# The Mamba scan adds its outputs into the residual by adding transfers from GpSimd; the second normalization reads one tensor

### What does this kernel compute?

```python
x = _L0_conv_ref(x, ...)                 # gated convolution and attention
t = _to_tokens(x)
t = t + _L1_attn_ref(_ln_t(t), ...)      # h_f + h_b, two Mamba scans, one on reversed tokens
t = t + _L1_ffn_ref(_ln_t(t), ...)       # spectral unit
x = _from_tokens(t, x)

def _ln_t(v, eps=1e-5):
    m = jnp.mean(v, axis=-1, keepdims=True)
    s = jnp.var(v, axis=-1, keepdims=True)
    return (v - m) / jnp.sqrt(s + eps)

# in _L1_attn_ref
h_f = _mamba3(x, fwd...)
h_b = _mamba3(x[:, ::-1, :], bwd...)[:, ::-1, :]
return h_f + h_b
```

### What was edited?

Each output tile of the scan is added into the residual tensor by a transfer with `accum_op=ALU.add`, issued by GpSimd in the next half-step; before it issues, GpSimd waits until the transfer of the half-step before has landed. ScalarE issues no stores there. The second normalization loads one tensor and stores no sum; the last stage reads the residual from the same tensor.

```diff
-def layer_norm(nc, sems, name, addends, total, out, c_mean):
+def layer_norm(nc, sems, name, src, out, c_mean):
...
                         sp.wait_ge(centred, i * (2 * G) + (k + 1) * G)
-                        if total is not None:
-                            sp.wait_ge(sum_stored[k], i * 16 + 16)
-                        for a in range(na):
-                            sp.dma_start(flat(x[:, k, a]), views[a][:, i * 2 + k, :]).then_inc(loaded[k], 16)
+                        sp.dma_start(flat(x[:, k]), src_v[:, i * 2 + k, :]).then_inc(loaded[k], 16)
...
-                    for a in range(1, na):
-                        for t in range(G):
-                            if a > 1:
-                                v.wait_ge(summed, (i * 2 + k) * ((na - 1) * G) + (a - 2) * G + t + 1)
-                            v.tensor_tensor(x[:, k, 0, t], x[:, k, 0, t], x[:, k, a, t], ALU.add
-                                            ).then_inc(summed, 1)
...
-                        if total is not None:
-                            act.dma_start(tot_v[:, i * 2 + k, :], flat(x[:, k, 0])).then_inc(sum_stored[k], 16)
...
@@ mamba_scan, gpsimd @@
+                def add_total(it, d, t, S, first):
+
+                    S["ob"].now(pool, it, 1)
+                    if not first:
+                        pool.wait_ge(landed, it * 32 + 16 * d)
+                        pool.sem_inc(D[1 - d]["sig"]["taken"].sem, 1)
+                    hold(pool, passed_pool)
+                    pool.dma_start(tv[:, :, chunk(it, d), :], t["ob"][:], accum_op=ALU.add).then_inc(landed, 16)
+
-                def half(front, back, coming):
+                def half(front, back, coming, last, first=False):
                     if coming:
                         run(copy_in, coming)
                     if back:
                         run(decayed_state, back)
+                    if last:
+                        run(add_total, last, first)
+                    if back:
                         run(gates, back)
                     if front:
                         run(halo, front)
...
-                halves(pool, half)
+                half(None, None, (0, 0), None)
+                half((0, 0), None, (0, 1), None)
+                half((0, 1), (0, 0), (1, 0), None)
+                half((1, 0), (0, 1), (1, 1), (0, 0), True)
+                with pool.Fori(0, NCH - 3) as it:
+                    half((it + 1, 1), (it + 1, 0), (it + 2, 0), (it, 1))
+                    half((it + 2, 0), (it + 1, 1), (it + 2, 1), (it + 1, 0))
...
+                run(add_total, (NCH - 1, 1), False)
+                pool.wait_ge(landed, 32 * NCH)
@@ mamba_scan, scalar @@
                 def result(it, d, t, S):
                     S["omm"].now(act, it, 1)
-                    S["stored"].before(act, it, 16)
+                    S["taken"].before(act, it, 1)
                     dst = t["ob"][:] if d == 0 else t["ob"][:, :, ::-1]
                     act.activation(dst, t["D"][:].rearrange("p (b n) -> p b n", b=B), ACT.Copy).then_inc(S["ob"].sem, 1)
-                    S["ob"].now(act, it, 1)
-                    act.dma_start(ov[d][:, :, chunk(it, d), :], t["ob"][:]).then_inc(S["stored"].sem, 16)
@@ program @@
-    layer_norm(nc, sems, "ln2", [t0, hf, hb], t1, hn2, g["c_mean"])
-    spectral(nc, sems, g, hn2, t1, out)
+    layer_norm(nc, sems, "ln2", tok, hn2, g["c_mean"])
+    spectral(nc, sems, g, hn2, tok, out)
```

More of the change, by code:

```diff
@@ L86, in release @@
     sems.clear()
-def layer_norm(nc, sems, name, addends, total, out, c_mean):
+def layer_norm(nc, sems, name, src, out, c_mean):
     s = Scope(nc, sems, name)
-    na = len(addends)
     G, ITER = 4, TILES // 8
@@ L98, in layer_norm @@
         eps = s.sb("eps", [P, 1])
-        x = s.sb("x", [P, 2, na, G, BANK])
+        x = s.sb("x", [P, 2, G, BANK])
         xc = s.sb("xc", [P, 2, G, BANK])
@@ L105, in layer_norm @@
         var = s.ps("var", [P, G, BANK])
-        loaded, stored, sum_stored = ([s.sem(f"{n}{k}") for k in range(2)] for n in ("loaded", "stored", "sum_stored"))
-        w_in, summed, mean_done, centred, squared, var_done, logged, rooted, normed, eps_set = (
-            s.sem(n) for n in ("w_in", "summed", "mean_done", "centred", "squared", "var_done", "logged", "rooted",
+        loaded, stored = ([s.sem(f"{n}{k}") for k in range(2)] for n in ("loaded", "stored"))
+        w_in, mean_done, centred, squared, var_done, logged, rooted, normed, eps_set = (
+            s.sem(n) for n in ("w_in", "mean_done", "centred", "squared", "var_done", "logged", "rooted",
                                "normed", "eps_set"))
-        views = [a.rearrange("p (t n) -> p t n", n=G * BANK) for a in addends]
-        out_v = out.rearrange("p (t n) -> p t n", n=G * BANK)
-        tot_v = total.rearrange("p (t n) -> p t n", n=G * BANK) if total is not None else None
+        src_v, out_v = (a.rearrange("p (t n) -> p t n", n=G * BANK) for a in (src, out))
         flat = lambda ap: ap.rearrange("p g n -> p (g n)")
@@ L134, in centre @@
                 def centre(i, k):
-                    v.wait_ge(loaded[k], i * (16 * na) + 16 * na)
-                    for a in range(1, na):
-                        for t in range(G):
-                            if a > 1:
-                                v.wait_ge(summed, (i * 2 + k) * ((na - 1) * G) + (a - 2) * G + t + 1)
-                            v.tensor_tensor(x[:, k, 0, t], x[:, k, 0, t], x[:, k, a, t], ALU.add
-                                            ).then_inc(summed, 1)
+                    v.wait_ge(loaded[k], i * 16 + 16)
                     for t in range(G):
                         v.wait_ge(mean_done, (i * 2 + k) * G + t + 1)
-                        v.tensor_tensor(xc[:, k, t], x[:, k, 0, t], mean[:, t], ALU.subtract).then_inc(centred, 1)
+                        v.tensor_tensor(xc[:, k, t], x[:, k, t], mean[:, t], ALU.subtract).then_inc(centred, 1)
                 def scale(i, k):
@@ L168, in _ @@
                     for k in range(2):
-                        pe.wait_ge(loaded[k], i * (16 * na) + 16 * na)
+                        pe.wait_ge(loaded[k], i * 16 + 16)
                         for t in range(G):
-                            if na > 1:
-                                pe.wait_ge(summed, (i * 2 + k) * ((na - 1) * G) + (na - 2) * G + t + 1)
                             pe.wait_ge(centred, (i * 2 + k) * G + t + 1 + G)
-                            pe.matmul(mean[:, t], mean_w[:], x[:, k, 0, t], start=True, stop=True
+                            pe.matmul(mean[:, t], mean_w[:], x[:, k, t], start=True, stop=True
                                       ).then_inc(mean_done, 1)
@@ L183, in _ @@
                     act.sem_inc(stored[k], 16)
-                    act.sem_inc(sum_stored[k], 16)
                 act.wait_ge(eps_set, 1)
@@ L204, in _ @@
                     act.wait_ge(stored[k], 16 * (ITER + 1))
-                    if total is not None:
-                        act.wait_ge(sum_stored[k], 16 * (ITER + 1))
 PW = IMG + 2
@@ L840, in mamba_constants, with mamba @@
             "c_causal": np.tile(np.where(r[:, None] > r[None, :], MASK1, 0.0).astype(np.float32), (1, NH))}
-def mamba(nc, sems, g, hn, outs):
+def mamba(nc, sems, g, hn, total):
     s = Scope(nc, sems, "mb")
@@ L851, in mamba @@
         mamba_steps(nc, sems, g, hn, step)
-        mamba_scan(nc, sems, g, hn, step, outs)
+        mamba_scan(nc, sems, g, hn, step, total)
 def mamba_steps(nc, sems, g, hn, st):
@@ L995, in _, with mamba_scan @@
                              ).then_inc(row_low, 1)
-def mamba_scan(nc, sems, g, hn, st, outs):
+def mamba_scan(nc, sems, g, hn, st, total):
     s = Scope(nc, sems, "mm")
@@ L1004, in mamba_scan @@
                gmm=1, w=4, xtmm=2, btmm=1, bt=1, xd=2, xdd=2, yomm=2, ydmm=2, y=2, yadd=2, gate=2, stmm=2, stmp=1,
-               st=2, sq=4, rs1=1, rs=1, yn=4, ytmm=2, yta=2, omm=1, ob=1, stored=16)
-    FROM = dict(scalar="evac thz lexp th bt sq yn yta ob stored", vector="taps zs silu w xd y yadd st",
-                tensor="proj zmm lmm gmm xtmm btmm yomm ydmm stmm ytmm omm", gpsimd="xc halo xdd gate stmp rs1 rs",
+               st=2, sq=4, rs1=1, rs=1, yn=4, ytmm=2, yta=2, omm=1, ob=1, taken=1)
+    FROM = dict(scalar="evac thz lexp th bt sq yn yta ob", vector="taps zs silu w xd y yadd st",
+                tensor="proj zmm lmm gmm xtmm btmm yomm ydmm stmm ytmm omm", gpsimd="xc halo xdd gate stmp rs1 rs taken",
                 sync="xin rin")
@@ L1036, in mamba_scan @@
             D.append(t)
-        w_in, ready, passed_sp, passed_pool, passed_pe = (
-            s.sem(n) for n in ("w_in", "ready", "passed_sp", "passed_pool", "passed_pe"))
+        w_in, ready, passed_sp, passed_pool, passed_pe, landed = (
+            s.sem(n) for n in ("w_in", "ready", "passed_sp", "passed_pool", "passed_pe", "landed"))
         hv = hn.rearrange("p (b c n) -> p b c n", b=B, n=CH)
-        ov = [o.rearrange("p (b c n) -> p b c n", b=B, n=CH) for o in outs]
```

(24 more changed lines are left out.)

### What does the profiler show before the change?

One profiled execution on the slowest core, in us unless ns is written; L12 is line 12 of the kernel. 1 busy time (PEld: TensorE's weight loads), 2 busy tenths in 40 slices (PEclk: granted clock), 3 DMA queues, 4 the chain that ended last, 5 costly groups with the idle time before them and its releaser, 6 DMA issues. The chain is left out here.

```text
span 5107.3 us, 111249 instructions
## 1 busy us (share of the span) xinstructions
PE 4393.9 (86%) x41797; PEld 3086.1 (60%) x41980; DVE 2820.4 (55%) x4166; ACT 2335.4 (46%) x5018; POOL 983.5 (19%) x902
## 2 busy tenths in 40 slices
PE   7999967888866699999999996415999999999979
PEld 6777732222225477777777774213878787878865
DVE  2111056665421588888888885422655555555634
ACT  1111013554553477777777774402545444444520
POOL 2110012102000344444444441010000000000000
PEclk9999967998986799999999997657989899888979
DMA  1000011111123100000000003777333333233368
GB/s 51 29 33 16 10 43 50 38 38 50 50 84 125 30 26 28 28 26 27 28 28 28 28 24 148 268 112 217 78 82 82 82 75 89 73 87 76 87 142 234
DMA packets 350732, 364.06 MB, mean 71 GB/s; under 512 B 162160, under 2 KB 297456, under 8 KB 336432
## 3 DMA queue, kind: packets, MB, share of 16 engines
q1 hardware_dynamic: 290896, 236.78, 17.0%
q0 software_dynamic: 12480, 55.32, 4.4%
q10 hardware_dynamic: 47040, 67.12, 3.6%
HBM read 214.85 MB, written 139.98 MB: 69 GB/s over the span
## 5 line engine op out<-in xcount | busy, mean ns | idle before, releaser
L2159 DVE COPY cv_gm<-cv_pf 128x512 f32<-128x512 f32 x1024 | 664.6, 686 | 418.3 <-PE cv_pf L2079 417.6
L2195 ACT ACTIVATE cv_gm<-cv_pf 128x512 f32<-128x512 f32 x1024 | 562.9, 597 | 505.6 <-PE cv_pf L2079 504.7
L2079 PE MATMUL cv_pf<-cv_ph,st_mt 64*128 64x128 f32 x8192 | 620.1, 295 | 41.9 <-issue 41.7
L2079 PEld LDWEIGHTS cv_pf<-cv_ph,st_mt 64*128 64x128 f32 x8192 | 547.0, 204 | 158.2 <-issue 91.6
L2100 PE MATMUL cv_py<-cv_gm,cv_ux 128*32 128x128 f32 x16384 | 610.8, 292 | 12.3 <-issue 10.8
L1465 DVE SCALAR_TENSOR_TENSOR mm_acc<-mm_raw,mm_cw,mm_acc 128x512 f32<-128x512 f32 x576 | 488.2, 890 | 76.3 <-ACT mm_acc L1366 71.5
L2100 PEld LDWEIGHTS cv_py<-cv_gm,cv_ux 128*32 128x32 f32 x16384 | 451.8, 116 | 65.0 <-issue 21.0
L714 ACT ACTIVATE att_e<-att_sc 128x512 f32<-128x512 f32 (+1 forms) x576 | 303.9, 559 | 331.7 <-PE att_sc L601 176.2
L794 DVE TENSOR_REDUCE att_mp<-att_pu 128x1 f32<-128x512 f32 (+2 forms) x576 | 344.5, 640 | 166.4 <-PE att_pu L688 78.6
L2040 POOL DMA_DIRECT2D y_prod<-cv_yp x64 | 56.7, 887 | 1459.8 <-DVE cv_yp L2167 1459.8
L688 PE MATMUL att_pu<-att_ks,att_qs 128*128 128x512 bf16 (+3 forms) x541 | 222.7, 422 | 69.4 <-DVE att_mp L794 57.8
(11 more groups left out here) (263 smaller groups left out, 7971.0 us busy)
## 6 DMA issues: line engine op xcount, KB each, us to landing
y_prod<-cv_yp POOLq DMA_DIRECT2D x64, 512.0 KB, 4.0
cv_yr<-y_prod SPq DMA_DIRECT2D x256, 128.0 KB, 3.2
ln_x<-t SPq DMA_DIRECT2D x16, 1024.0 KB, 4.8
hn<-ln_y ACTq DMA_DIRECT2D x16, 1024.0 KB, 4.6
mm_xin<-hn SPq DMA_DIRECT2D x64, 256.0 KB, 3.1
u<-dft_uo SPq DMA_DIRECT2D x16, 1024.0 KB, 4.6
cv_u<-u SPq DMA_DIRECT2D x128, 128.0 KB, 3.0
z_hat<-cv_zo SPq DMA_DIRECT2D x64, 256.0 KB, 3.6
```

The lines of the kernel that those rows point to most:

```text
L2079: mm = pe.matmul(pf[:, n % 2, r, x * P:(x + 1) * P], mt[rows, par, half, 4 * n + x, :], ph[rows, k, par * P:(par + 1) * P], start=True, st ...
L2159: copy(gm[:, unit % 2, :, e0:e0 + 4], pf[:, n % 2, side].rearrange("p (x n) -> p n x", x=4)).then_inc(ready, 1)
L2195: evicting(act, lambda dst, src: act.activation(dst, src, ACT.Copy), 0)
```

### How fast was the old version?

| | us |
|---|---|
| median of 3 runs | 5098.51 |
| profiled execution, own time | 5110.01 |
| its span | 5107.3 |
| TensorE (PE) busy | 4393.9 (86%) |
| VectorE (DVE) busy | 2820.4 (55%) |
| ScalarE (ACT) busy | 2335.4 (46%) |
| GpSimd (POOL) busy | 983.5 (19%) |
| scan's half-steps, from about 1750 to 3130 in the span | 64 |
| GpSimd issue of a 512 KB store in the convolution (L2040), mean | 0.887 |
| ScalarE issue of a scan output's store (L1416), one | 0.56 |
| HBM read / written over the span | 214.85 MB / 139.98 MB |

### What happened to the run time?

The kernel needs nearly the same time, 0.48% less.

The changed kernel took 5083.6 us in the median (5066.54 to 5126.59), the kernel before 5111.01 us (5085.37 to 5137.69), 20 runs each: a ratio of 0.9952, 95% interval 0.993 to 0.9974, or 24.5 us less by the ratio (13 to 36).

A forecast was written before the change was run, and what follows sets the result against it. The prediction took TensorE as the scan's limit (busy 191.95 of 200 us), so its pace stays. It summed 5098.5 - 20.4 (second normalization) + 3 (scan's end) = 5081 us, 8 in 10 between 5050 and 5125.

The forecast's parts named there:

- the second normalization: Second normalization: losing two loads, one store and 64 additions, it becomes as long as the first, 142.7 to 122.3 us: -20.4 us.
- The scan's pace stays: Mamba scan: TensorE is the limit; GpSimd's issue and the landing hide inside each half-step of about 21.4 us: no change.
- ScalarE's relief: Mamba scan: one issue of about 0.56 us per half-step leaves ScalarE; TensorE did not wait for it, so nothing counted.
- The issue on GpSimd: Scan, before the gates, where GpSimd idled 7.37 us: an issue of 0.887 us, even three times that, is hidden.
- The landing: Scan, waited for one half-step later: the adding transfer lands in an estimated 5 to 10 us, inside 21.4 us.
- the strongest way to the other side: Scan: landing outlasts a half-step (say 24 us), GpSimd stalls before the gates, about 5240 us; slower by over 1%: 0.11.
- +3 us at the scan's end: Scan's end: the last adding transfer is exposed, issued and landed about 3 us later than the plain store.
- The sum: Whole kernel: 5098.5 us before, -20.4 for the second normalization, +3 at the scan's end, giving 5081 us.

### Why was the prediction right, and where a step was off?

**The main cause: the second normalization, 23.2 us shorter (142.7 to 119.5 us in the profiles).** The prediction gave 20.4 us, from the first normalization's 122.3 us. With the normalization changed and the old scan kept, it took 119.1 us and the kernel 0.9929 (0.99 to 0.9959) of the time before, so the scan is not needed for the gain. The term was mis-sized by 2.8 us. The prediction took it that the second normalization would become as long as the first; in the three profiles in which both have the one-tensor form the first took 121.6 to 122.4 us and the second 118.4 to 119.5, so it is 2.2 to 4.0 us shorter. Against the first one of the kernel before, the 2.8 us lie in three parts of about 1.0 each: from first mean matmul to first store, in the tile distances, and behind the last store. Why they are shorter stays open.

**What in the normalization made it, which the prediction did not ask.** It is two parts and a small remainder. Some 13 us are the seven distances from one tile's store to the next, 15.3 us in the mean, that became 13.4. What paced them was neither the 64 additions (left out: still 15.4 us) nor the bytes. It was a wait: with all bytes and additions kept and only the sum in a buffer of its own, so that the next load did not wait for the landing of the sum's store, the tiles were 13.4 us apart and the stage took 129.6 us. One load and no stored sum, with the additions kept, gave 13.3 us. What holds the tiles at 13.3 to 13.4 us then was not asked. Another 8.6 us are the fill: the first mean matmul stood 14.2 us behind the first issue and stands 5.7 us behind it now; of this the additions are 3.2 us (11.0 without them) and the two further loads 5.4 us (8.9 with one load and the additions). The last 1.2 us lie between the first mean matmul and the first store.

**"The scan's pace stays": right.** First to last evicted tile took 1363.6 us after the change; of five profiles with the old store three show 1363.3 to 1363.6 us and two (the kernel before and the one with the sum in its own buffer) 1367.0 and 1367.1. In those two the granted clock fell some 30 us ahead of the last eviction (0.70 and 0.50 in 10 us in which the changed kernel has 1.00), so the 3.4 us are not counted as a gain of the change. TensorE was busy 191.97 of 200 us after the change, 191.95 before. With the scan changed and the old normalization kept the kernel took 1.0008 (0.9979 to 1.0036) of the time before. ScalarE's relief, one issue of 0.56 us per half-step, brought nothing, as forecast: it was not what TensorE waited for.

**The issue on GpSimd: the size was off, the place was right.** GpSimd was to issue the transfer where it idles before the gates. The prediction took 0.887 us from another store and allowed three times that; it was 1.285 us. The idle time before the gates shrank from 238.4 to 170.0 us in 600 us, and was not used up. The Trainium skill, "SBUF — State Buffer", section "SBUF: two separate sides", warns that a transfer issued by GpSimd can starve while VectorE runs an instruction that holds the port they share. The trace shows no such case here: the 64 issues took 1.272 to 1.441 us, and the transfers landed in 4.1 to 5.9 us.

**The landing: overestimated.** Expected were 5 to 10 us from an adding transfer's issue to its landing, and 4.6 us was measured (4.1 to 5.9). So the strongest way to the other side, a landing longer than the half-step of 21.4 us and some 5240 us in all, was far off: the wait one half-step later found the transfer landed each time.

**"+3 us at the scan's end": right in size, not from its own parts.** From the last eviction to the next stage went 4.8 us before and 7.8 us after; with a plain store from GpSimd it was 5.8, so two of the three are the adding and one the place on GpSimd's queue. The prediction's own landing of 5 to 10 us, against 2.6 before, would have given 2.4 to 7.4 us and the later issue on top; its 3 stood at the low edge of that.

**The sum.** By stages the change is -23.2 + 3.0 = -20.2 us, inside the 13 to 36 us of the measured ratio; the prediction had -17.4 and 5081 us, and 5083.6 was measured. The nearness of these two figures is partly luck: the median of before moved from 5098.5 us in 3 runs to 5111.0 in 20, from which -17.4 us gives 5093.6, and the stages behind vary by 92 us between profiles of equal code. The 4 us between the stages' sum and the ratio's middle are not assigned to anything; they are well inside the interval.

### What carries over to other kernels?

When a stage that loads, adds up and stores a sum loses two loads, a store and the additions, ask which wait its tiles hang on before the gain is put down to bytes or to additions: here the load of the next tile waited for the landing of the store from the same buffer, and one more buffer took 13 us off the stage, more than half of the 23. That kernel ran once, in 5157.6 us, with its later stages at a low clock, so its gain in the whole is not shown. In this kernel the transfer that GpSimd issues cost nothing in the scan, because it stands where GpSimd waits anyway and its landing is asked for a step later; its price showed only at the stage's end. In a kernel whose executions differ by 50 us with the same code, compare the stages' lengths across several profiles: the 3.4 us by which the scan differed in one pair went with the clock and not with the change.

### What did the runs show of the hardware that was not expected?

Adding has a price of its own. The same 256 KB, issued by GpSimd from the same tile to the same place, took 0.776 us to issue and 2.7 us to land as a plain store, and 1.285 us and 4.6 us as an adding one. The queue's row (packets, MB, share of the 16 engines' time; 1650 to 3300 us) shows why the DMA share rose; the changed kernel first, the plain store second:

```profile
q0 software_dynamic: 35056, 24.91, 10.8%
```

```profile
q0 software_dynamic: 6384, 24.91, 4.9%
```

The same 24.91 MB, of which the 64 transfers are 16.8, but 28672 packets more, 448 for each of the 64, and more than twice the engines' time. The Trainium skill, "DMA: Bandwidth & Descriptors", section "Anatomy of one DMA — SWDGE (gpsimd) path", fits a transfer from this queue as about 2.0 us plus its bytes at 436 GB/s; an estimate from that page is 2.6 us for 256 KB. The plain store's 2.7 us agrees, and the adding one's 4.6 us is 2 us above it. The Trainium skill, "DMA: Bandwidth & Descriptors", section "SWDGE vs HWDGE vs iDMA", has adding during a transfer as something that only GpSimd's queue can do, which is why the store had to move there to add; no run here tried it from another queue.

A second: with the sum in a buffer of its own, each transfer of the normalization took longer (the sum's store 12.5 us instead of 5.8) while the stage got shorter. Here the time to landing of one transfer was no measure of what the stage paid for it.
